# Matmuls without a use in the opening of a fused attention and mixture-of-experts kernel, and its ternary weights on one engine

### What does this kernel compute?

```python
x = x + attention(layernorm(x), ctx)   # q, k, v, and the probabilities rounded to 8 bits
x = x + experts(layernorm(x))

def weight_quant(w):                   # per matrix: 8 experts x (gate, up, down), each 256 x 256
    s = 1.0 / clip(mean(abs(w)), EPS, None)
    return clip(round(w * s), -1.0, 1.0) / s        # ternary
def bitlinear(x, w): return act_quant(x) @ weight_quant(w).T

idx = argmax(x @ router_w.T)
for e in range(8):
    y = bitlinear(square(relu(bitlinear(x, wg[e]))) * bitlinear(x, wu[e]), wd[e])
    out = out + where(idx == e, y, 0.0)
```

### What does the change do?

Matmuls of a constant tile of ones into the bank ffn, whose results nobody reads, are added: 10 between the turned keys and the first scores, 10 ahead of slot 0, 3 in each of slots 0 to 15, 2 in each of slots 16 to 18 and 24 to 26. DVE limits all 24 matrices and ACT none; POOL scales gates and ups two a slot in slots 10 to 17 as before, and the downs one a slot in slots 19 to 26 (before: two a slot in slots 18 to 21). DVE limits each one slot after it is scaled.

```diff
+    W_FROM, W_EACH, DOWN_W_FROM = 10, 2, 19

+        def scaled_in(t, u):
+            at = 8 * t[1] + u if t[0] is None else 0
+            gates_ups = [W_EACH * (at - W_FROM) + i for i in range(W_EACH)]
+            downs = [GATES_UPS + at - DOWN_W_FROM]
+            return ([n for n in gates_ups if 0 <= n < GATES_UPS]
+                    + [n for n in downs if GATES_UPS <= n < GATES_UPS + EXPERTS])
+        def ternary_in(t, u):
+            return scaled_in(*unit(t, u - 1))

 ScalarE:
-            def weights_ternary(n):
-                for i in range(n + 1, n + W_EACH, 2):
-                    act.wait_ge(w_scaled, i + 1)
-                    nc.scalar.activation(made(i), rounded_weights(i), ACT.Sign).then_inc(w_ready_act, 1)
...
-                    if t[0] is None and 0 <= 8 * t[1] + u - W_FROM - 1 < 3 * EXPERTS // W_EACH:
-                        weights_ternary(W_EACH * (8 * t[1] + u - W_FROM - 1))
 GpSimd:
-                    if t[0] is None and 0 <= 8 * t[1] + u - W_FROM < 3 * EXPERTS // W_EACH:
-                        for n in range(W_EACH):
-                            weights_scaled(W_EACH * (8 * t[1] + u - W_FROM) + n)
+                    for n in scaled_in(t, u):
+                        weights_scaled(n)
 VectorE:
-            def weights_ternary(n):
-                for i in range(n, n + W_EACH, 2):
+            def weights_ternary(numbers):
+                for i in numbers:
                     dve.wait_ge(w_scaled, i + 1)
                     nc.vector.tensor_scalar(made(i), rounded_weights(i), -1.0, 1.0, ALU.max, ALU.min) \
                         .then_inc(w_ready, 1)
...
+                    weights_ternary(ternary_in(t, u))
 TensorE:
-                        pe.wait_ge(w_ready, GATES_UPS // 2)
-                        pe.wait_ge(w_ready_act, GATES_UPS // 2)
+                        pe.wait_ge(w_ready, GATES_UPS)
...
+            FILL = (3,) * PAIRS + (3,) * PAIRS + (2,) * 3 + (0,) * (PAIRS - 3) + (2,) * 3
+            def fill(count):
+                for i in range(count):
+                    nc.tensor.matmul(ffn[:, :], ones_b[:, 0:P], ones_b[:, :], start=True, stop=True)
+            def fill_slot(at):
+                if at > W_FROM - 1:
+                    pe.wait_ge(w_step_ready, 1)
+                if at >= 3 * PAIRS:
+                    after(pe, h_done, (None, 0))
+                fill(FILL[at])
...
+                    if t[0] is None and 8 * t[1] + u < len(FILL):
+                        fill_slot(8 * t[1] + u)
                     if t[0] is None and 8 * t[1] + u == W_FROM - 1:
...
+            pe.wait_ge(kT_ready, 2)
+            fill(10)
             for i in range(2):
                 pe.wait_ge(k_chain[i], 4)
             pe.wait_ge(kT_ready, KC)
             score((None, 0), 0)
             pe.wait_ge(v_chain, 2 * DC + 2)
             score((None, 0), 1)
             pe.wait_ge(qT_done.sem, 1)
             turn_norm((None, 1), front, ln1, ln1_done, lnT1_psum)
+            fill(10)

             run(pe, tile_work)
```

More of the change, by code:

```diff
@@ L46, in cross_attention_moe @@
     WP_AT = 6
-    W_FROM, W_EACH = 10, 2
+    W_FROM, W_EACH, DOWN_W_FROM = 10, 2, 19
     GATES_UPS = 2 * EXPERTS
@@ L244, in cross_attention_moe @@
         w_ready = sem("w_ready")
-        w_ready_act = sem("w_ready_act")
         x_ln_in = [sem(f"x_ln_in{i}") for i in range(2)]
@@ L1497, in _ @@
             turn_keys(3)
[L1498 to L1505, removed]
             FFN_PARTS = 4
@@ L1558, in down @@
                     if number(t) == 0:
-                        pe.wait_ge(w_ready, 3 * EXPERTS // 2)
-                        pe.wait_ge(w_ready_act, 3 * EXPERTS // 2)
+                        pe.wait_ge(w_ready, 3 * EXPERTS)
                     if number(t) in (TILES - 4, TILES - 1):
@@ L1666, in tile_work @@
                                          start=True, stop=True).then_inc(w_sum_psum, 1)
+            pe.wait_ge(kT_ready, 2)
+            fill(10)
+            for i in range(2):
+                pe.wait_ge(k_chain[i], 4)
+            pe.wait_ge(kT_ready, KC)
+            score((None, 0), 0)
+            pe.wait_ge(v_chain, 2 * DC + 2)
+            score((None, 0), 1)
+            pe.wait_ge(qT_done.sem, 1)
+            turn_norm((None, 1), front, ln1, ln1_done, lnT1_psum)
+            fill(10)
             run(pe, tile_work)
```

### Where does the old version spend its time?

One profiled execution on the slowest core, in us unless ns is written; L12 is line 12 of the kernel. 1 busy time (PEld: TensorE's weight loads), 2 busy tenths in 40 slices (PEclk: granted clock), 3 DMA queues, 4 the chain that ended last, 5 costly groups with the idle time before them and its releaser, 6 DMA issues.

```text
span 365.8 us, 9012 instructions
## 1 busy us (share of the span) xinstructions
PE 325.0 (89%) x2500; PEld 177.9 (49%) x2500; DVE 315.0 (86%) x702; ACT 294.3 (80%) x711; POOL 166.7 (46%) x503
## 2 busy tenths in 40 slices
PE   8967788998899999999999899999999999998885
PEld 3532234444444454555555455545464545455543
DVE  3797988888969999998999999899998999998654
ACT  1589998989779888899798979798979799997421
POOL 6313217787334535353535353544445453534431
PEclk9995556559679999998999999899989899989989
DMA  7984656656757667867766667676778766976001
GB/s 266 396 298 76 129 102 122 121 99 140 108 107 130 139 133 154 145 133 150 127 139 128 148 124 157 122 158 129 156 119 149 128 125 129 154 145 138 9 14 43
DMA packets 154388, 50.20 MB, mean 137 GB/s; under 512 B 144814, under 2 KB 151982, under 8 KB 154352
## 3 DMA queue, kind: packets, MB, share of 16 engines
q1 hardware_dynamic: 152448, 45.06, 62.3%
q10 hardware_dynamic: 1904, 4.72, 3.4%
HBM read 12.20 MB, written 2.10 MB: 39 GB/s over the span
## 4 chain that ended last, share of the span: by engine, by line
PE 33%; DVE 21%; ACT 21%; issue 15%; POOL 5%; DMA 1%; DVEq 1%; SPq 1%; ACTq 0%; POOLq 0%
ACT probs L627 14%; DVE s_max L988 12%; PE scores L1424 6%; PE front L1398 4%; PE ffn L1522 3%; POOL nb L793 3%; PE ffn L1574 2%; PE heads_out L1445 2%; PE scores L1522 2%; PE back L1534 2%; POOL nb L789 2%; PE back L1385 2%; PE back L1551 1%; DMA probsT<-probs 1%; PE scores L1574 1%
## 5 line engine op out<-in xcount | busy, mean ns | idle before, releaser
L627 ACT ACTIVATE probs<-scores,nb,q_scale 128x512 uint8<-128x512 f32 x256 | 197.0, 780 | 33.5 <-POOL nb L793 32.8
L988 DVE TENSOR_REDUCE s_max<-scores 128x2 f32<-128x1024 f32 x128 | 155.3, 1214 | 21.5 <-PE scores L1424 20.4
L1424 PE MATMUL scores<-kT,qT 48*128 48x512 bf16 x256 | 87.9, 434 | 22.5 <-ACT probs L627 18.0
L789 POOL TENSOR_TENSOR nb<-s_max,q_nscale 128x2 f32<-128x2 f32 x128 | 30.4, 238 | 146.8 <-DVE s_max L988 132.3
L1424 PEld LDWEIGHTS scores<-kT,qT 48*128 48x128 bf16 x256 | 20.9, 94 | 82.4 <-ACT probs L627 57.6
L1522 PE MATMUL ffn<-gu_w,am 128*128 128x512 bf16 x224 | 58.3, 384 | 0.0
L1445 PEld LDWEIGHTS heads_out<-V,probsT 128*128 128x128 f16 x1024 | 37.4, 98 | 31.0 <-issue 24.2
L627 ACT ACTIVATION_READ_ACCUMULATOR probs<-scores,nb,q_scale 128x1 f32 x256 | 51.7, 202 | 0.0
L1445 PE MATMUL heads_out<-V,probsT 128*128 128x16 f16 x1024 | 46.1, 172 | 0.7 <-DMA probsT<-probs 0.5
L793 POOL TENSOR_TENSOR nb<-nb,ln_levels 128x2 f32<-128x2 f32 x128 | 37.1, 290 | 10.0
L1574 PE MATMUL ffn<-dn_w,hm 128*128 128x256 bf16 x192 | 30.9, 295 | 0.4 <-DVE hm L1189 0.4
(11 more groups left out here) (181 smaller groups left out, 513.7 us busy)
## 6 DMA issues: line engine op xcount, KB each, us to landing
w_raw<-in_w_experts ACTq DMA_DIRECT2D x5, 768.0 KB, 13.7
w_raw<-in_w_experts SPq DMA_DIRECT2D x3, 768.0 KB, 13.2
x_ln<-in_x SPq DMA_DIRECT2D x16, 128.0 KB, 2.4
x_res<-in_x SPq DMA_DIRECT2D x16, 128.0 KB, 2.4
out_x<-y SPq DMA_DIRECT2D x16, 128.0 KB, 1.8
probsT<-probs SPq DMA_TRANSPOSE x127, 3.1
ctxT<-in_ctx_t ACTq DMA_DIRECT2D x1, 512.0 KB, 3.5
wkv_sb<-in_wkv SPq DMA_DIRECT2D x2, 256.0 KB, 7.1
```

Source lines behind the costliest of these rows:

```text
L627: nc.scalar.activation(low[:, j, :, 0], scores[i][:, j, :], ACT.Exp, bias=nb[:, i, j:j + 1], scale=q_scale[:, parity(t), hd:hd + 1], accum ...
L789: nc.gpsimd.tensor_tensor(nb0[:, i, :], s_max[:, i, :], q_nscale[:, parity(t), 2 * pair:2 * pair + 2], ALU.mult) \
L988: nc.vector.tensor_reduce(s_max[:, pair % 2, :], scores[pair % 2][:, :, :], axis=AX.X, op=ALU.max) \
L1424: last = nc.tensor.matmul(scores[pair % 2][:, j, :], qT[r, parity(t), pair, :], kT[r, pair, :], start=True, stop=True)
```

### What were the times without the change?

| | |
|---|---|
| time, median of 3 | 369.3 us |
| profiled execution: time, span | 367.64 us, 365.8 us |
| PE busy, share of the span | 325.0 us, 89% |
| DVE | 315.0 us, 86% |
| ACT | 294.3 us, 80% |
| POOL | 166.7 us, 46% |
| mean granted clock of PE | 0.888 |

### Did it help?

The edit saved 1.2% of the run time.

The kernel after took 364.54 us (median of 6, 362.99 to 366.65) against 369.0 us before (6 runs, 367.48 to 371.25): ratio 0.9881, interval 0.9843 to 0.9918. Run once more in a later session it took 363.7 us (6 runs) against 368.86 us (11 runs): 0.9863, interval 0.9816 to 0.991. The forecast was 365.0 us. A ratio is taken over the fast runs and a median over all of them, and the quotient of two medians differs from the ratio by up to 0.003.

What follows compares the result with a forecast made beforehand. The prediction took PE's low clock in the opening 120 us as the loss, with DVE binding tile 1; front and tile 0 0.8, tile 1 0.5, tile 2 1.4, tile 3 1.6 us off 369.3 gave 365.0 us, range 361.5 to 370.0.

Steps and rivals of the forecast that it cites:

- extra work on PE brings the higher of its two clocks: Opening 120 us: extra matmuls keep PE busy where it waited, giving 2.4 GHz through most of this stretch.
- Front and tile 0: Share of the 4.9 us loss placed in the waits of the front and tile 0: 0.8 us to win.
- the 4.9 us that four tiles lose against the steady pace: First four tiles, from the first query rounding to the fifth pass: 20.2 us a tile against 19.0 us afterwards.
- Tile 1: Slots 11 to 18: DVE, 92% busy already, takes 8 more ternaries and binds the tile; 0.5 us to win.
- Tile 2: Share of the 4.9 us loss placed in the waits of tile 2: 1.4 us to win.
- Tile 3: Share of the 4.9 us loss placed in the waits of tile 3: 1.6 us to win.
- The sum: Gains of the front and first four tiles together: 4.3 us off 369.3 us, likeliest 365.0 us.
- The extra matmuls fit into PE's free time: Slots and front: at 2.4 GHz the 60 matmuls of the slots and 20 around the front fit PE's idle time.
- The way to slower that the forecast named: Six slots: clock still drops, three matmuls a slot add 1.2 us to PE, 372.6 us; slower by over 1%: 0.13.

### Why was the prediction right in its sum and wrong in two of its terms?

- **The main cause: TensorE's clock in the opening 100 us.** The 80 matmuls without a use, added alone to the kernel before, took the time to 0.9929 of before (interval 0.9888 to 0.997); the moved weights alone left it at 1.0016 (0.9979 to 1.0053). The forecast that extra work on PE brings the higher of its two clocks held: from 68 to 80 us the granted clock went from 0.50 to 0.83, from 31 to 52 us from 0.50 to 0.92. The matmuls alone are some 30 to 60% of the gain by the whole times (1.5 to 2.6 us of 4.5 to 5.2) and most of it in the opening, by the steps between the query roundings (2.1 us of 2.6 and 3.0). The Trainium skill, "TensorE: Matmul & The Clock Gate", section "What's actually happening", says that the default state is the throttled one and that activity releases it; the traces agree, since the clock fell in the front's waits (0.59 from 24 to 36 us, PE busy for 6.76 of 12 us) and stayed at 1.00 there once they were filled (10.24 of 12 us).
- **Front and tile 0, forecast 0.8 us: right in size, but outside its own account.** From the rounding of tile 0's queries to that of tile 2's the time fell from 37.56 to 36.69 us, by 0.9 us. 0.7 us of it are the front and the first slots: with only the 20 matmuls ahead of slot 0 that first step was 18.21 us, against 18.95 before. The forecast split the 4.9 us that four tiles lose against the steady pace, and that stretch begins only behind this step. Of the 4.9 us themselves 1.9 and 2.3 us were won in two traces.
- **Tile 1, forecast 0.5 us because DVE would bind it: the small gain was right, the reason incomplete.** The step over tile 1 went from 20.52 to 20.84 and, in a second trace, 19.96 us, with DVE 93% and 96% busy. But DVE is full there in part because of POOL: with POOL's scaling of gates and ups cut to an eighth of its columns, and all of DVE's limits kept, the step fell to 18.1 us and DVE's busy time by 1.9 us, while its idle time did not fall (0.73 and 0.97 us). A limit that starts during one of POOL's scalings takes 0.73 us, one that starts after it 0.28 us. The forecast took DVE's instructions at 0.375 us, an average over both kinds, and gave POOL no part in this tile. How much POOL's queue ahead of the bias and rstd adds is open.
- **Tile 2, forecast 1.4 us: too large.** Measured were 0.8 to 0.9 us. Neither half gives it alone: the step was 19.66 to 19.69 us with both, 21.45 us with the matmuls alone and 20.93 us with the moved weights alone, against 20.53 before. DVE is 97% busy in it after the change (19.1 of 19.7 us), with the limits of the downs, so a quicker PE has little left to win there.
- **Tile 3, forecast 1.6 us: too large.** Measured were 0.6 to 1.2 us, at a clock of 0.86 to 0.88 in this tile, hardly over the 0.86 of before. Here the forecast was wrong that the higher clock would last: the last matmuls without a use stand in slot 26 and had run when this step began, so nothing was added to fill PE's waits in it. Where the clock did hold, in the one trace of the matmuls alone (1.00), the tile took 18.65 us, 2.6 us less than before. Why it held there and not with the moved weights is open.
- **The sum: right, with a part that the traces do not place.** The opening shortened by 2.6 and 3.0 us in two traces, against 4.3 forecast, yet the medians fell by 369.0 - 364.54 = 4.5 and 368.86 - 363.7 = 5.2 us. Behind the opening, where all kernels of this study do the same work, their traces differ by up to 6.2 us (243.0 to 249.2 us), more than the 1.5 to 2.6 us that are missing, and the two traces of the whole change lie on both sides of that of before (246.9 and 243.8 against 245.8 us). No run settles it. So the total came out well partly by luck.
- **The extra matmuls fit into PE's free time: only nearly.** At the higher clock three took 0.65 us and stood on the chain; at the lower one 1.28 us. The way to slower that the forecast named, with the clock down and each matmul at double cost, is real but short: without the front's 20 matmuls the slots' 60 met the lower clock, the first step grew from 18.3 to 20.2 us, and the clock was 0.50 from 31 to 36 us and 0.95 from 36 to 40 us. That kernel still took 0.9952 of before (0.9913 to 0.999).
- **The moved weights**, which relieve ACT and load DVE, show no gain while PE is slow (1.0016). Together with the matmuls they may be worth some 0.5% (0.9863 and 0.9881 for the whole change, 0.9929 for the matmuls alone), but those intervals overlap. In the traces they win 1.8 us in tile 2 over the matmuls alone, and tile 3 takes 1.4 to 2.0 us more.

### What carries over to other kernels?

A stretch at half clock is worth filling only where PE, or a chain through PE, ends the wait; before counting the distance to the steady pace as gain, look at which other engine is near its full share there. Put the filling ahead of the stretch as well, so that it begins at the higher clock: filling that meets the lower clock costs double (1.28 against 0.65 us for three matmuls here) and stands on the path. Where one engine is nearly full, compare the lengths of its like instructions: if some take twice as long, look at what a helper engine runs at that moment (here POOL's scalings), however idle the helper looks on average. And before a run is to choose between two causes, ask whether its edit can move only one of them: cutting POOL's work here shortened DVE's as well.

### What did the runs show of the hardware that was not expected?

- The mean clock says little about the time by itself. In the 35 executions of the kernel before, the five fastest (364.48 to 366.1 us) had clocks of 0.901 to 0.906 and the seven from 369.0 to 369.8 us had 0.875 to 0.889: about 4 us for 0.02. The whole change lifted the median clock from 0.88 to 0.962, 0.08, for 5 us. Two things that go together are no proof of a cause: it may be that a low clock costs several times more in the steady tiles than in the opening, where POOL, DVE and ACT hold the pace too, or that what makes an execution long also lowers its clock.
- An eighth of the columns only halved a POOL instruction, from 757 to 367 ns.
- DVE's limit of one 128x512 matrix took 366 ns on average beside POOL's full scaling and 287 ns beside the small one. Single ones took 0.73 us when they started during a scaling of POOL and 0.28 us after one; the cast of the queries took 0.72 us during a scaling and 0.34 us without. The maxima, which read the scores, took 1.22 us in both kernels. The Trainium skill, "GPSIMD Engine Reference", section "1. Specifications", says that POOL's interfaces to SBUF are shared with VectorE, with contention for DVE instructions in a 2-port mode or with two inputs from SBUF; the lengthening in this trace fits that, though no run here shows in which mode these instructions ran.
